# A graph network's four layers on one core: earlier hand-on between pipeline steps, weights made ready in front, result coefficients for two chunks at once

**Profiler page.** One profiled execution on the slowest core, in us unless ns is written; L12 is line 12 of the kernel. 1 busy time (PEld: TensorE's weight loads), 2 busy tenths in 40 slices (PEclk: granted clock), 3 DMA queues, 4 the chain that ended last, 5 costly groups with the idle time before them and its releaser, 6 DMA issues. The chain is left out here.

```text
span 5333.7 us, 93546 instructions
## 1 busy us (share of the span) xinstructions
PE 3558.4 (67%) x18936; PEld 2422.2 (45%) x18936; DVE 3761.2 (71%) x15046; ACT 3062.3 (57%) x8922; POOL 2893.8 (54%) x2795
## 2 busy tenths in 40 slices
PE   3388587999998969999976777756000024447764
PEld 1166466999996744444454555533000001124432
DVE  7888557999997952222287777788488877758763
ACT  5765244555555644555497566655366655559752
POOL 0067674666665642222100777757777744477377
PEclk9999798999999989999999999988555556669987
DMA  5623582111116953333399899956222223332132
GB/s 168 212 60 49 177 250 80 32 30 31 30 30 162 219 140 90 92 91 91 101 399 359 284 311 309 314 172 181 69 74 76 76 89 121 115 95 69 39 89 66
DMA packets 525363, 726.02 MB, mean 136 GB/s; under 512 B 128660, under 2 KB 287892, under 8 KB 525176
## 3 DMA queue, kind: packets, MB, share of 16 engines
q1 hardware_dynamic: 434232, 578.41, 34.7%
q0 software_dynamic: 90944, 145.77, 10.5%
HBM read 411.36 MB, written 326.86 MB: 138 GB/s over the span
## 5 line engine op out<-in xcount | busy, mean ns | idle before, releaser
L1353 ACT ACTIVATE mlp_g<-mlp_psG,mlp_b 128x512 f32<-128x512 f32 x392 | 269.3, 687 | 332.1 <-PE mlp_psG L1329 331.6
L1368 DVE SCALAR_TENSOR_TENSOR mlp_u<-mlp_psU,mlp_b,mlp_t 128x512 f32<-128x512 f32 x98 | 73.6, 751 | 531.6 <-PE mlp_psU L1335 531.6
L1384 POOL DMA_INDIRECT mlp_attr_rows<-in_edge_attr,dst_edge x196 | 195.2, 996 | 457.9 <-DMA attr_sorted<-mlp_attr_rows 424.1
L1384 POOL DMA_INDIRECT edge_from_rows<-normed_stream,edge_twice x196 | 211.2, 1077 | 368.6 <-DVE edge_twice L1724 309.2
L1000 POOL DMA_INDIRECT attend_hs<-normed,attend_gidx x196 | 283.0, 1444 | 212.8 <-ACT attend_gidx L1082 178.5
L2548 PE MATMUL fold_psF<-dst_through,ones 128*128 128x1 f32 x2 | 0.6, 347 | 574.1 <-PEq L142 574.1
L1148 PE MATMUL attend_psM<-ident,attend_prod 128*128 128x128 f32 x3136 | 382.3, 275 | 0.8 <-DVE attend_prod L1070 0.8
L1148 PEld LDWEIGHTS attend_psM<-ident,attend_prod 128*128 128x128 f32 x3136 | 375.2, 192 | 3.6 <-DVE attend_prod L1070 1.4
L1329 PE MATMUL mlp_psG<-mlp_t,mlp_w 128*128 128x512 f32 x784 | 354.3, 595 | 13.1 <-ACT mlp_t L1347 13.1
L1335 PE MATMUL mlp_psU<-mlp_g,mlp_w 128*128 128x512 f32 x784 | 352.3, 592 | 0.0
L1391 POOL DMA_INDIRECT out<-fold_y,dst_last x196 | 194.2, 991 | 224.9 <-ACT fold_y L2516 172.3
(11 more groups left out here) (590 smaller groups left out, 12993.0 us busy)
## 6 DMA issues: line engine op xcount, KB each, us to landing
normed_stream<-norm_xh SPq DMA_DIRECT2D x98, 512.0 KB, 4.7
edge_xh<-normed_stream SPq DMA_DIRECT2D x196, 256.0 KB, 6.0
norm_xin<-in_x SPq DMA_DIRECT2D x194, 256.0 KB
normed<-norm_h SPq DMA_DIRECT2D x98, 256.0 KB, 2.0
sum_h<-normed SPq DMA_DIRECT2D x98, 256.0 KB
attended<-sum_y SPq DMA_DIRECT2D x98, 256.0 KB
moments_y<-attended SPq DMA_DIRECT2D x98, 256.0 KB
mlp_out<-moments_turned SPq DMA_DIRECT2D x98, 256.0 KB
```

The costliest lines, as they stand in the source:

```text
L1353: nc.scalar.activation(g[:, u % 2, m, :], psG[m][:], ACT.Gelu, bias=b1[:, m:m + 1]).then_inc(G_sb, 1)
L1384: pool.indirect_dma_start(out=dst, out_offset=None, in_=table, in_offset=bass.IndirectOffsetOnAxis(ap=idx, axis=0), bounds_check=bound, oo ...
```

**Starting point.**

| what | us |
|---|---|
| median of 3 runs (lowest, highest) | 5331.92 (5328.84, 5342.7) |
| the profiled execution's own time, its span | 5335.46, 5333.7 |
| whole span, busy: TensorE, VectorE, ScalarE, GpSimd | 3558.4, 3761.2, 3062.3, 2893.8 |
| fold stage, GpSimd scatters (196): busy, idle before them | 194.2, 224.9 |
| filter stage, GpSimd gathers (196): busy, idle before them | 200.0, 59.6 |
| last update, GpSimd scatters (196): busy, idle before them | 198.2, 83.5 |
| 4400 to 4420 (one fold step a turn): VectorE, ScalarE busy | 16.07, 11.30 |
| 4900 to 4940 (filter): VectorE, ScalarE, GpSimd busy | 33.03, 37.35, 30.86 |

**Computes.**

```python
def layer1(h):                                   # edge messages, then the first update
    m = relu(concatenate([h[src], h[dst]], axis=1) @ W_edge + b_edge)
    rst = (1.0 + eps[0]) * h + segment_sum(m, dst)
    return relu(rst @ W1 + b1) @ W2 + b2

def layer2(h):                                   # the fold and its results
    messages = mobius_add(h[src], -h[dst])
    def body(out, em):                           # one edge after the other
        m, idx = em
        return out.at[idx].set(mobius_add(out[idx], m)), None
    total, _ = scan(body, zeros, (messages, dst))
    aggr = mobius_scalar_mul(1.0 / maximum(count, 1.0), total)
    return mobius_add(h, aggr)                   # needs |h|^2, |aggr|^2 and h.aggr per row

def layer3(h):                                   # the filter, then the last update
    C = 0.5 * (cos(edge_weight * (pi / 6.0)) + 1.0)
    W = (ssp(edge_attr @ mlp_w1 + mlp_b1) @ mlp_w2 + mlp_b2) * C[:, None]
    agg = segment_sum((h @ lin1_w)[src] * W, dst)
    return ssp(agg @ lin2_w + lin2_b) @ lin_w + lin_b
# ssp(v) = softplus(v) - log(2)
```

**Modification.** The first update uses weights that the edge stage before it keeps, and its ScalarE list has the norm's last phase earlier. In the fold stage the coefficient chain is worked out for two neighbouring chunks at once, in every second turn; squares and dots are made two places ahead; in odd turns ScalarE scales before its fold work, and VectorE finishes ahead of its second half; the batches of lengths end at multiples of four. The filter's lists go from lags up to 10 to lags up to 7, in another order, and the filter's start loads and prepares the weights and the bias parts of the last update. The last update's lists go from lags up to 8 to lags up to 6.

```diff
-                sp.dma_start(w1[:], L1["W1"][:, :]).then_inc(weights, 16)
-                sp.dma_start(w2[:], L1["W2"][:, :]).then_inc(weights, 16)
-                sp.dma_start(b1[:], column(L1["b1"])).then_inc(weights, 16)
-                with nc.allow_non_contiguous_dma("one value to all partitions"):
-                    sp.dma_start(eps1[:], L1["eps"].rearrange("(a b) -> a b", a=1).broadcast_to([P, 1])).then_inc(weights, 16)
-
...
-                each_phases(act, n, [(4, root), (1, take), (2, relu), (4, apply)], R)
+                each_phases(act, n, [(4, root), (4, apply), (1, take), (2, relu)], R)
...
-    ready, c = (t - 2) // 2 * 2, 0
+    ready, c = (t - 2) // 4 * 4, 0
...
-    assert t == KEPT and 2 * c <= ready
-    middle = (ready + KEPT) // 2 // 2 * 2
+    assert t == KEPT
+    middle = (ready + KEPT) // 2 // 4 * 4
+    assert 2 * c <= middle
...
-                def coefs(c):
-                    i = place[c]
+                def dots(i):
+                    if i >= len(order):
+                        return
                     landed(dve, got, i, i % R)
-                    dve.wait_ge(ready, 1 + batch_of[c])
-                    for j, (v, t) in enumerate(lanes.tiles(c)):
-                        last = nc.vector.scalar_tensor_tensor(junk[:, j, :], rows_in[:, i % R, j, :], 1.0, total(v, t),
-                                                              ALU.mult, ALU.mult, accum_out=dot[:, j:j + 1])
+                    for j, (v, at) in enumerate(lanes.tiles(order[i])):
+                        col = column_of(i, j)
+                        last = nc.vector.scalar_tensor_tensor(junk[:, i % 2 * J + j, :], rows_in[:, i % R, j, :], 1.0, total(v, at),
+                                                              ALU.mult, ALU.mult, accum_out=dot[:, i // 2 % 2, col:col + 1])
                     last.then_inc(dot_done, 1)
-                    f, y = lanes.of(factor, c), lanes.of(y2, c)
-                    dve.wait_ge(sq_done, i + 1)
-                    ch.step(i)
-                    nc.vector.tensor_scalar(less[:], x2[:, i % 2, :], -1.0, 1.0, ALU.mult, ALU.add)
-                    ch.link(nc.vector.tensor_tensor(small(prod[:]), small(x2[:, i % 2, :]), y, ALU.mult))
-                    dve.wait_ge(dot_done, i + 1)
-                    ch.link(nc.vector.tensor_tensor(small(xy[:]), small(dot[:]), f, ALU.mult))
-                    nc.vector.tensor_tensor(small(less[:]), small(less[:]), f, ALU.mult)
-                    nc.vector.scalar_tensor_tensor(small(part[:]), small(xy[:]), 2.0, y, ALU.mult, ALU.add)
-                    ch.link(nc.vector.scalar_tensor_tensor(den[:], xy[:], 2.0, prod[:], ALU.mult, ALU.add))
-                    ch.link(nc.vector.tensor_scalar(capped[:], den[:], 1.0, HYP_EPS, ALU.add, ALU.max))
-                    ch.link(nc.vector.reciprocal(inv[:], capped[:]))
-                    after(dve, tmp_done, i)
-                    nc.vector.scalar_tensor_tensor(al[:], part[:], 1.0, inv[:], ALU.add, ALU.mult).then_inc(coef, 1)
-                    ch.link(nc.vector.tensor_tensor(be[:], less[:], inv[:], ALU.mult))
...
+                def coefs(w):
+                    m, x = wide(w), x2[:, w % 2, :]
+                    dve.wait_ge(ready, 1 + batch_of[order[2 * w]])
+                    f, y = steps_at(factor, w), steps_at(y2, w)
+                    dve.wait_ge(sq_done, min(2 * w + 2, len(order)))
+                    ch.step(w)
+                    nc.vector.tensor_scalar(less[:, 0:m], x[:, 0:m], -1.0, 1.0, ALU.mult, ALU.add)
+                    ch.link(nc.vector.tensor_tensor(lane_view(prod, w), lane_view(x, w), y, ALU.mult))
+                    dve.wait_ge(dot_done, min(2 * w + 2, len(order)))
+                    ch.link(nc.vector.tensor_tensor(lane_view(xy, w), lane_view(dot[:, w % 2, :], w), f, ALU.mult))
+                    nc.vector.tensor_tensor(lane_view(less, w), lane_view(less, w), f, ALU.mult)
+                    nc.vector.scalar_tensor_tensor(lane_view(part, w), lane_view(xy, w), 2.0, y, ALU.mult, ALU.add)
+                    ch.link(nc.vector.scalar_tensor_tensor(den[:, 0:m], xy[:, 0:m], 2.0, prod[:, 0:m], ALU.mult, ALU.add))
+                    ch.link(nc.vector.tensor_scalar(capped[:, 0:m], den[:, 0:m], 1.0, HYP_EPS, ALU.add, ALU.max))
+                    ch.link(nc.vector.reciprocal(inv[:, 0:m], capped[:, 0:m]))
+                    after(dve, tmp_done, 2 * w - 2)
+                    nc.vector.scalar_tensor_tensor(al[:, w % 2, 0:m], part[:, 0:m], 1.0, inv[:, 0:m], ALU.add, ALU.mult).then_inc(coef, 1)
+                    ch.link(nc.vector.tensor_tensor(be[:, w % 2, 0:m], less[:, 0:m], inv[:, 0:m], ALU.mult))
 
                 def finish(c):
...
+                    for j, (v, at) in enumerate(lanes.tiles(c)):
+                        col = column_of(i, j)
+                        last = nc.vector.scalar_tensor_tensor(res[:, i % 2, j, :], total(v, at), be[:, i // 2 % 2, col:col + 1],
+                                                              scaled[:, i % 2, j, :], ALU.mult, ALU.add)
                     last.then_inc(res_done, 1)
...
+                dots(0)
+                dots(1)
                 for steps, c, span in turns:
                     i = batches.index(span) if span else None
+                    even = c is not None and place[c] % 2 == 0
                     if steps:
                         fold_begin(steps[0])
                     if span:
                         measure(i)
-                    if c is not None:
-                        coefs(c)
+                    if even:
+                        coefs(place[c] // 2)
+                    elif c is not None:
+                        finish(c)
                     if span:
                         bound_lengths(i)
...
                     if len(steps) > 1:
                         fold_begin(steps[1])
+                    if even:
+                        finish(c)
                     if c is not None:
-                        finish(c)
+                        dots(place[c] + 2)
                     if len(steps) > 1:
...
 
-                def squares(c):
-                    i = place[c]
+                def squares(i):
+                    if i >= len(order):
+                        return
                     landed(act, got, i, i % R)
-                    after(act, coef, i - 1)
+                    after(act, coef, i // 2 - 1)
                     after(act, sq_done, i)
                     for j in range(J):
-                        last = nc.scalar.activation(junk2[:, j, :], rows_in[:, i % R, j, :], ACT.Square,
-                                                    accum_out=x2[:, i % 2, j:j + 1])
+                        col = column_of(i, j)
...
                     after(act, res_done, i - 1)
                     for j in range(J):
-                        last = nc.scalar.mul(scaled[:, i % 2, j, :], rows_in[:, i % R, j, :], al[:, j:j + 1])
+                        col = column_of(i, j)
+                        last = nc.scalar.mul(scaled[:, i % 2, j, :], rows_in[:, i % R, j, :], al[:, i // 2 % 2, col:col + 1])
                     last.then_inc(tmp_done, 1)
                 def stream_rows(i):
                     act.wait_ge(y_ps, i + 1)
...
+                squares(0)
+                squares(1)
                 for steps, c, span in turns:
                     i = batches.index(span) if span else None
+                    odd = c is not None and place[c] % 2 == 1
                     if steps:
                         state_norm(steps[0])
+                    if odd:
+                        scale(c)
+                    if steps:
                         fold_scale(steps[0])
                     elif span:
...
-                        scale(c)
+                        if not odd:
+                            scale(c)
                         if place[c]:
                             stream_rows(place[c] - 1)
...
                         nc.scalar.activation(steps_of(th, i), steps_of(lg, i), ACT.Tanh).then_inc(thd, 1)
-                    if c is not None and place[c] + 1 < len(order):
-                        squares(order[place[c] + 1])
+                    if c is not None:
+                        squares(place[c] + 2)
                 stream_rows(len(order) - 1)
 
...
                                  (b1[:], column(L3["mlp_b1"])), (b2[:], column(L3["mlp_b2"]))):
                     sp.dma_start(dst, src).then_inc(weights, 16)
+
+                for dst, src in ((ends.w1, L3["lin2_w"][:, :]), (ends.w2, L3["lin_w"][:, :]), (ends.b1, column(L3["lin2_b"]))):
+                    sp.dma_start(dst[:], src).then_inc(ends_got, 16)
+                sp.wait_ge(blank, 3)
+                for i in range(3):
+                    sp.dma_start(bias[32 * i:32 * i + 1, :], row(L3["lin_b"])).then_inc(biases, 16)
 
                 def load(c, u):
 
...
                 pool.memset(w1[:], 0.0).then_inc(padded, 1)
                 pool.memset(attr_in[:], 0.0).then_inc(padded, 1)
```

(152 more changed lines are left out.)

13 lines of the change are left out of this document (2 added, 11 removed).

**Forecast.** GpSimd was taken to set the pace except in the fold, where it waits for VectorE. Fold 30, filter 10, last update 10 and first update 3 sum to 53 us, so about 5280 us, range 5256 to 5310.

**Outcome.** The kernel now needs 1.1% less time.

The changed kernel takes 5272.93 us (median of 4 runs, 5271.78 to 5277.69) against 5332.45 us before (median of 4 runs): ratio 0.9886, 95% interval 0.9871 to 0.9902, so the kernel is 1.1% faster. The profiled execution has a span of 5270.1 us against 5333.7 us, 63.6 us less, and the two traces place it as follows.

What follows compares the result with a forecast made beforehand.

Steps and rivals of the forecast that it cites:

- What bounds the fold: Fold stage: GpSimd waits for VectorE, which alternates with ScalarE; the last 14 chunks run at GpSimd's pace and give nothing.
- Where the fold's gain comes from: Fold stage: one chain for two chunks takes 0.75 us off 35 turns, 26 us; earlier dots and squares give 7 us.
- The filter: Filter stage: three steps fewer at about 4 us shorten the drain by 11 us; three memsets take back 1 us.
- The rival way: Filter stage: engines wait inside a step, growing it from 5.2 to 6.5 us: 64 us, about 5343 us; slower 0.04.
- The last update: Last update, its start: weights and bias ready and two steps fewer give 6 us and 4 us.
- The first update: First update: without its own weight loads it gives 3 us; its scatters are at GpSimd's pace.

**Why the forecast of 5280 us came close, and where its steps were off.**

The main cause of the gain is the fold stage. Its own part of the change, put alone into the kernel before, took the time from 5332.3 to 5287.6 us, 44.7 of the 59.5 us. The forecast had 30 us for it, and 53 us in all, so the range of 5256 to 5310 us held 5272.9. That the sum came so near is in part luck: by the traces the fold gave 14.3 us more than forecast and the filter 7.1 us less.

- **What bounds the fold.** It was forecast that GpSimd waits there for VectorE, which alternates with ScalarE, until the last 14 chunks. This was right: pairs of turns with one fold step went from 14.23 to 11.46 us, and the gain came where GpSimd had waited: 32.7 us up to the 25th chunk, 10.1 up to the 36th, 0.6 over the last 14. In the changed kernel GpSimd waits once in such a pair, 1.28 us, of which it leaves 0.30 between any two transfers; so about 1 us of a pair is all that is left to win there.

- **Where the fold's gain comes from: this step failed.** The forecast took the chain of coefficients, 1.49 us of VectorE for a chunk and now 1.55 for two, as 0.75 us off every turn, 26 us by itself, and gave the earlier dots and squares 0.2 us a turn, 7 us. In the traces of before and after the chain's share is close to that, 1.43 us for a pair of turns, but the waits of VectorE for ScalarE fall by 1.22 us, 0.61 a turn and not 0.2. And the chain's share does not come by itself: with the pairing alone, the dots put back just ahead of the coefficients and odd turns scaled late, a pair took 13.50 us and the fold was only 6.6 us shorter than before. An odd turn without a chain leaves VectorE with nothing to do while ScalarE scales the fold's rows: a new wait of 0.84 us appeared in it, and the waits of a pair rose from 2.18 to 2.88 us, which took back 0.70 of the 1.43. The placing is the other part: dots two places ahead, and odd turns scaled and finished early. With it, but the chain run a second time in odd turns, the fold was 23.7 us shorter than before. Both together shorten it by 44.3 us, 14.0 more than 6.6 and 23.7, since one takes work from VectorE and the other gives it work to do while it waits. Taking one of the three pieces out of the whole change costs 20.6 us (the chain run a second time in odd turns), 28.2 us (dots back at the pair) and 22.2 us (odd turns scaled late, one run); these sum to more than the gain for the same reason. No run had early scaling without the pairing: an odd chunk can be scaled early only because its coefficients were made in the turn before. Nor did a run try the squares' place or the ends of the batches apart.

- **The filter: one term was left out.** Three steps fewer were forecast to cut the drain by 11 us, less 1 us for memsets. The drain from last gather to last add went from 48.4 to 39.1 us, and the three memsets cost 0.8 us. But the forecast had no term for the gathers themselves, and they took longer: 205.6 us in all instead of 200.0, so the stage gained 2.9 us and not 10. The move is VectorE's subtraction of one row from all gathered rows. With VectorE's product phase put ahead of it again, as before, and the short lags kept, the gathers took 200.0 us and the drain stayed at 39.1 (one run). The order of VectorE's phases is the cause, not the lags.

- **The rival way.** The forecast named one way to a slower kernel: the shorter lags make the engines wait for each other, so that a filter step grows from 5.2 to 6.5 us. From first to last gather the stage took 264.0 us instead of 258.4, 0.1 us for each of 49 chunks, and the order of phases explains that.

- **The last update.** Forecast 10 us, measured 9.4: the first sums follow the carry by 1.53 instead of 8.23 us, 6.7, and the first scatter follows the first sums by 15.0 instead of 17.9 us. Scatters then run at GpSimd's pace (256.9 us from first to last, 256.7 before). The forecast had 6 and 4 us for the two parts. No run tried this stage's change apart.

- **The first update.** Forecast 3 us, measured 2.6 from the last edge add to the first scatter, though its sums begin 5.0 us sooner after that add; VectorE then waits 3.67 us for a transfer of rows, where it waited 0.31. Over all traces this way took 28.7 and 31.3 us with the first update of before and 23.4 to 26.1 us with the changed one, so 2.6 is its least. No run tried it apart.

- **What is not explained by the change.** Ahead of the fold the profiled run was 4.3 us shorter than this. Over the traces of eight kernels the last edge add began between 3475.7 and 3492.3 us, and ahead of it the change alters only where the weights are kept, so a difference of this size lies within the spread between executions.

**What to carry to other kernels.**

Where two engines hand work back and forth, work saved on one of them counts in full only if something else is ready to run in the place that it leaves (here 6.6 us came without that, 44.3 with it); move independent work (here the dots of a later chunk) into the waits, and look at every wait after each move, since the pieces don't add. Where an engine's durations grow without any wait, look at what another engine runs at the moment its instructions begin, and try the order of phases.

**What the runs showed of the hardware that was not expected.**

A gather of GpSimd lasts longer when it begins early in VectorE's move, an operation that reads two tiles of SBUF. VectorE's timeline in the changed kernel's filter:

```profile
4757.85 0.69 DVE L2811 TENSOR_TENSOR edge_moved<-edge_rows,still_rows 128x512 f32<-128x512 f32 x1
...
4775.48 0.69 DVE L2811 TENSOR_TENSOR edge_moved<-edge_rows,still_rows 128x512 f32<-128x512 f32 x1
```

and GpSimd's beside it:

```profile
4756.69 1.00 POOL L1384 DMA_INDIRECT edge_rows<-out,dst_other  x1 [0.30 <-issue]
4757.99 1.42 POOL L1384 DMA_INDIRECT edge_rows<-out,dst_other  x1 [0.30 <-issue]
4759.72 1.00 POOL L1384 DMA_INDIRECT edge_rows<-out,dst_other  x1 [0.30 <-issue]
...
4774.85 1.00 POOL L1384 DMA_INDIRECT edge_rows<-out,dst_other  x1 [0.30 <-issue]
4776.15 1.00 POOL L1384 DMA_INDIRECT edge_rows<-out,dst_other  x1 [0.30 <-issue]
```

The gather of 4757.99 begins 0.14 us after the move and lasts 1.42 us instead of 1.00; the move ends 0.55 us into it. The gathers around the move of 4775.48 keep their 1.00 us: one was 0.63 us along when the move began, the other began 0.02 us before its end. The long gather ends 0.87 us after the move does (4759.41 and 4758.54).

In this trace 28 of the 31 gathers that begin while a move runs last over 1.05 us, and 3 of the other 165; in the kernel before it is 20 of 27, mostly beginning 0.3 us in and lasting 1.25 us, and with the product phase ahead of the move 18 of 19. All 66 began 0.06 to 0.48 us into the move and end 0.85 to 0.88 us after it. Their time above 0.997 us, the median of a gather, and that of the others that begin in a move, sums to 10.0 us in the changed kernel, 4.7 before and 4.5 with the product phase ahead, which is nearly all of the 5.6 us. Where a gather began in the first 0.04 us of a move, it kept its 1.00 us and the move took 0.72 to 0.77 us instead of 0.69. So the order of phases decides how often a gather begins in a move, and how early.

The Trainium skill, page "SBUF — State Buffer", section "SBUF: two separate sides", says that VectorE and GpSimd share one pair of ports as an exclusive lock, which a VectorE operation with two SBUF inputs holds against a GpSimd operation that reads SBUF. The trace agrees with it as far as the gather's 1.42 us against 1.00 goes; no run here shows the port itself.
